# Expert sums in slices, reordered seam work, a layer norm on ScalarE: an audio tower on one core

### Which function is being tuned?

```python
# 64 clips of 10240 samples
h = relu(cnorm(conv0(x)))            # 128 channels, 2048 steps
h = relu(cnorm(conv1(h)))            # 512 steps
h = relu(cnorm(conv2(h)))            # 256
f = relu(cnorm(conv3(h))).T          # 128 steps x 128 channels a clip
z = gelu(gelu(f @ w1 + b1) @ w2 + b2)            # hidden 512
imp = sigmoid(z @ w3 + b3) + 1e-5; imp = imp / sum(imp) * 64
cs = cumsum(imp)                                 # places of 64 pooled steps
wmat = differences of relu(cs - arange(64))      # pooling weights
h = relu(cnorm(wmat.T @ f))
h = h + attention(layernorm(h))                  # 64 features, softmax over 128
# experts: one of 16 for each clip, two layers, and one shared expert
y = layernorm(h); y = relu(y @ Wi.T + bi)
for l in range(2):
    y = relu(y @ Ws[l].T + bs[l] + y @ Wr[l, e].T + br[l, e] + y)
out = h + y @ Wo.T + bo
```

### Which lines change?

GpSimd first adds the identity to the shared expert's two matrices (256 columns), and then the shared expert to four experts at a time, in eight instructions where there were two over 16 experts each and a third that added the identity to all 32 matrices. In the drain TensorE takes 20, 20 and 16 MLP pieces in steps 16, 17 and 18, where it took 18, 18 and 12, most of them behind the matmuls of the variances; ScalarE's GELUs for them are placed to match. In round 0 the importance's sum, sigmoid and cumulative sum move forward on VectorE and ScalarE. The layer norm ahead of the experts is no longer two-operand arithmetic of VectorE (minus mean, times inverse deviation) in four instructions a group; VectorE computes minus mean times inverse deviation in one 128x4 instruction, and ScalarE applies scale and bias in four.

```diff
@@ -183,7 +183,7 @@
                      ("bv", [P, 2, P], F32), ("bo", [P, D], F32), ("wi", [P, P], F32), ("wo", [P, D], F32),
                      ("LG", [B, KC, T3], F32), ("csT", [P, B, 2], F32), ("WM", [P, SLOTS, GS, D], F32),
                      ("FT", [P, W, GS, P], F32), ("st", [P, SLOTS, 3, GS, 6], F32), ("mv", [P, SLOTS, 3, GS, 2], F32),
-                     ("sd", [P, SLOTS, 3, 2, GS], F32), ("Xn", [P, SLOTS, 2, P], F32), ("H0", [P, SLOTS, GS, D], F32),
+                     ("sd", [P, SLOTS, 3, 3, GS], F32), ("Xn", [P, SLOTS, 2, P], F32), ("H0", [P, SLOTS, GS, D], F32),
                      ("Xa", [P, SLOTS, 2, GS, D], F32), ("imp", [B, T3], F32), ("impn", [B, T3], F32),
                      ("ones", [B, T3], F32), ("steps_between", [P, GS, 2, D], F32), ("cs_less_n", [P, 2 * GS, D + 1], F32),
                      ("cs", [B, T3 + 1], F32), ("isum", [B, 2], F32), ("iota", [P, D + 1], F32), ("route", [1, B], I32),
@@ -291,6 +291,7 @@
 
 
 TAIL_LOADS = 9
+SUMMED = 4
 
 
 class Signals:
@@ -649,9 +651,9 @@
             elif g == NG:
                 order = [gelu_ahead] * 3 + relus[:5] + [gelu_ahead] + relus[5:] + centres + [gelu_ahead]
             elif g == NG + 1:
-                order = [gelu_ahead] * 2 + relus[:2] + [gelu_ahead] * 2 + relus[2:] + centres + [gelu_ahead]
+                order = [gelu_ahead] * 3 + relus[:2] + [gelu_ahead] + relus[2:] + centres + [gelu_ahead]
             else:
-                order = relus
+                order = [gelu_ahead] * 3 + relus
             for work in order:
                 work()
@@ -1030,11 +1032,11 @@
             if conv1_on:
                 conv1(g, 0, fills(0))
             if g >= NG:
-                pull(ahead_steps, 2)
+                pull(ahead_steps, 0 if g == NG else 2)
             if has(g, "batch"):
                 variances(g - 1, 1 - par)
             if g >= NG:
-                pull(ahead_steps, 10)
+                pull(ahead_steps, 15 if g == NG else 14)
             if conv1_on:
                 conv1(g, 1, fills(1))
                 conv1(g, 2, fills(2))
@@ -1050,20 +1052,20 @@
             elif conv1_on:
                 pull(ahead_steps, 2)
                 conv3(g, {2: spread_next, 10: spread_next})
-                pull(ahead_steps, 1)
                 conv2(g, 0, {})
                 pull(ahead_steps, 1)
                 conv2(g, 1, {})
+                pull(ahead_steps, 1)
             elif g == NG:
                 for pieces in (0, 1, 1, 1, 1):
                     spread_next()
                     pull(ahead_steps, pieces)
                 conv3(g, {4: spread_next, 8: spread_next})
-                pull(ahead_steps, 2)
+                pull(ahead_steps, 1)
                 conv2(g, 0, {})
                 conv2(g, 1, {})
             elif g == NG + 1:
-                for pieces in (0, 3, 3):
+                for pieces in (0, 2, 2):
                     spread_next()
                     pull(ahead_steps, pieces)
                 conv3(g, {})
@@ -1241,13 +1243,15 @@
 
     def gpsimd(pool):
         pool.wait_ge(tail_loaded, 16 * TAIL_LOADS)
+        mats = wsh[:, :, 0:P]
+        nc.gpsimd.tensor_tensor(mats, mats, ident[:, :].unsqueeze(1).broadcast_to([P, 2, P]), ALU.add)\
+            .then_inc(tail_summed, 1)
+        pool.wait_ge(tail_summed, 1)
         for part in range(2):
-            shared_part = wsh[:, part, :].unsqueeze(1).broadcast_to([P, NE, EW])
-            nc.gpsimd.tensor_tensor(wx[:, part], wx[:, part], shared_part, ALU.add).then_inc(tail_summed, 1)
-        pool.wait_ge(tail_summed, 2)
-        mats = wx[:, :, :, 0:P].rearrange("p l e h -> p (l e) h")
-        nc.gpsimd.tensor_tensor(mats, mats, ident[:, :].unsqueeze(1).broadcast_to([P, 2 * NE, P]), ALU.add)\
-            .then_inc(tail_summed, 1)
+            shared_part = wsh[:, part, :].unsqueeze(1).broadcast_to([P, SUMMED, EW])
+            for e in range(0, NE, SUMMED):
+                some = wx[:, part, e:e + SUMMED, :]
+                nc.gpsimd.tensor_tensor(some, some, shared_part, ALU.add).then_inc(tail_summed, 1)
         pool.wait_ge(imp_in, 32)
         pool.wait_ge(half.ready, 2)
         for q in range(SLOTS):
@@ -1447,7 +1452,7 @@
 
     rounds = range(-LAG["front"], ROUNDS + 1)
     def sync(sp):
-        sp.wait_ge(tail_summed, 3)
+        sp.wait_ge(tail_summed, 1 + 2 * NE // SUMMED)
         sp.wait_ge(s.logit_sums, NG)
 
         def fetch(q):
@@ -1531,6 +1536,14 @@
                                            scale=D ** -0.5, bias=mx[:, q % S, 1, c:c + 1])
             ins.then_inc(probs_ready, 1)
 
+        def layer_norm_second(q):
+            act.wait_ge(shifted, q + 1)
+            until(act, norm_turned[2], q - S + 1)
+            for c in range(GS):
+                ins = nc.scalar.activation(Xa[:, q % S, 1, c, :], H1[:, q % S, c, :], ACT.Identity,
+                                           scale=sd[:, q % S, 2, 1, c:c + 1], bias=sd[:, q % S, 2, 2, c:c + 1])
+            ins.then_inc(normed[2], 1)
+
         def probs_t(q):
             act.wait_ge(probs_turned, q + 1)
             until(act, attended, q - S + 1)
@@ -1560,6 +1573,8 @@
             for q in groups(k, "first"):
                 first(q)
                 yield
+            if k == 0:
+                importance_sigmoid(nc, act, half, sb)
             for q in groups(k, "experts"):
                 hidden0(q)
                 yield
@@ -1578,8 +1593,10 @@
             for q in groups(k, "first"):
                 queries_keys(q)
                 yield
+            for q in groups(k, "second"):
+                layer_norm_second(q)
+                yield
             if k == 0:
-                importance_sigmoid(nc, act, half, sb)
                 importance_out(nc, act, half, sb, bank[W:2 * W])
 
     def vector(dve):
@@ -1652,6 +1669,12 @@
                                               sd[:, q % S, 1 + i, 1, c:c + 1], ALU.subtract, ALU.mult)
             ins.then_inc(normed[1 + i], 1)
 
+        def less_mean(q):
+            dve.wait_ge(invroot[2], q + 1)
+            until(dve, normed[2], q - S + 1)
+            nc.vector.scalar_tensor_tensor(sd[:, q % S, 2, 2, :], mv[:, q % S, 2, :, 0], -1.0, sd[:, q % S, 2, 1, :],
+                                           ALU.mult, ALU.mult).then_inc(shifted, 1)
+
         def moments_second(q):
             moments_of(2, GS, lambda j: H1[:, q % S, j, :], h1_ready, 1.0, q)
@@ -1669,6 +1692,8 @@
             for q in groups(k, "front"):
                 features(q)
                 yield
+            if k == 0:
+                importance_add(nc, dve, half, sb, s)
             for q in groups(k, "first"):
                 moments_first(q)
                 yield
@@ -1679,7 +1704,7 @@
                 layer_norm(0, H0, q)
                 yield
             if k == 0:
-                importance_add(nc, dve, half, sb, s)
+                importance_cumulate(nc, dve, half, sb)
             for q in groups(k, "second"):
                 residual(q)
                 yield
@@ -1693,13 +1718,11 @@
                 outputs(q)
                 yield
             for q in groups(k, "second"):
-                layer_norm(1, H1, q)
+                less_mean(q)
                 yield
             for q in groups(k, "first"):
                 values(q)
                 yield
-            if k == 0:
-                importance_cumulate(nc, dve, half, sb)
 
     def tensor(pe):
         def turn_features(q):
```

More of the change, by code:

```diff
@@ L399, in __init__ @@
         self.out_done = sem("out_done")
+        self.shifted = sem("shifted")
         self.o_ready = sem("o_ready")
@@ L1434, in pool_attend_experts @@
     half, S = halves[1], SLOTS
+    shifted = s.shifted
     def front_bank(q):
```

### What did one profiled run look like?

The page is one execution under the profiler, slowest core; times in us unless marked ns, Lnnn a source line. Parts: engine busy times, 40 slices in busy tenths (PEclk is TensorE's granted clock), DMA queues, the critical chain, the costliest instruction groups (busy, mean ns, idle before and its releaser), DMA issues.

```text
span 1203.0 us, 16284 instructions
## 1 busy us (share of the span) xinstructions
PE 1080.7 (90%) x5159; PEld 814.9 (68%) x5178; DVE 801.0 (67%) x1786; ACT 625.0 (52%) x1163; POOL 306.4 (25%) x758
## 2 busy tenths in 40 slices
PE   5754999999999999999999987885999999499897
PEld 4643677777777777777677665664777777378686
DVE  5996367667766677667766786646334563789983
ACT  2433455566656665566656665542334333366565
POOL 1454221222122221212222210005000522446641
PEclk9556999999999999999999999997999999889998
DMA  3453111101111211101111100011000000211222
GB/s 127 136 170 115 37 28 28 37 22 28 25 37 28 71 28 28 31 25 28 28 37 28 28 1 1 0 51 42 1 1 1 1 2 1 71 37 54 77 63 59
DMA packets 46356, 48.44 MB, mean 40 GB/s; under 512 B 14811, under 2 KB 43518, under 8 KB 43646
## 3 DMA queue, kind: packets, MB, share of 16 engines
q1 hardware_dynamic: 40626, 29.96, 8.0%
q0 software_dynamic: 5120, 17.31, 6.0%
q10 hardware_dynamic: 524, 0.12, 0.0%
HBM read 25.14 MB, written 13.63 MB: 32 GB/s over the span
## 4 chain that ended last, share of the span: by engine, by line
PE 67%; DVE 21%; ACT 5%; issue 4%; DMA 1%; POOL 1%; ACTq 0%; another core or an unknown queue 0%; DVEq 0%; POOLq 0%
PE bank L937 26%; PE bank L1363 16%; PE bank L961 11%; PE bank L919 5%; DVE Xa L1651 3%; PE bank L986 3%; DVE A L759 2%; PE bank L997 2%; DVE st L1589 2%; DVE ps L728 2%; PE bank L1376 1%; DVE A L1319 1%; DVE red L715 1%; DVE mv L1593 1%; DVE rr L827 1%
## 5 line engine op out<-in xcount | busy, mean ns | idle before, releaser
L937 PE MATMUL bank<-A,wc 128*128 128x512 f32 x1536 | 413.7, 406 | 0.0
L937 PEld LDWEIGHTS bank<-A,wc 128*128 128x128 f32 x1536 | 292.4, 190 | 74.1 <-ACT sq L583 11.7
L759 DVE SCALAR_TENSOR_TENSOR A<-bank,A 128x512 fp32r<-128x512 f32 x256 | 171.7, 682 | 139.5 <-ACT A L570 139.2
L570 ACT ACTIVATE A<-bank 128x512 fp32r<-128x512 f32 x256 | 149.8, 599 | 133.0 <-PE bank L919 128.5
L1363 PE MATMUL bank<-A,R 128*128 128x512 f32 x768 | 189.2, 400 | 19.8 <-DVE A L1321 15.2
L1363 PEld LDWEIGHTS bank<-A,R 128*128 128x128 f32 x768 | 146.5, 192 | 52.0 <-DVE A L1321 12.5
L961 PE MATMUL bank<-A,wc 128*128 128x512 f32 x576 | 155.5, 409 | 1.4 <-DVE A L790 1.4
L581 ACT ACTIVATE Y<-bank,bc 128x512 f32<-128x512 f32 x112 | 77.0, 688 | 123.4 <-PE bank L937 88.3
L919 PE MATMUL bank<-R,W 128*128 128x512 f32 x256 | 107.3, 422 | 33.0 <-DMA R<-scratch 25.3
L961 PEld LDWEIGHTS bank<-A,wc 128*128 128x128 f32 x576 | 109.6, 190 | 26.6 <-DVE A L790 2.3
L1275 ACT ACTIVATE Y<-bank,cols 128x512 f32<-128x512 f32 x64 | 44.0, 688 | 137.3 <-PE bank L1363 137.1
(11 more groups left out here) (160 smaller groups left out, 1440.1 us busy)
## 6 DMA issues: line engine op xcount, KB each, us to landing
scratch<-S SPq DMA_DIRECT2D x44, 256.0 KB, 2.2
R<-scratch POOLq DMA_DIRECT2D x64, 176.0 KB, 3.3
GW<-wx SPq DMA_DIRECT2D x64, 129.0 KB, 2.2
R<-scratch POOLq DMA_DIRECT2D x64, 88.0 KB, 3.6
xs<-in_xpad SPq DMA_DIRECT2D x1, 2562.5 KB, 9.8
wx<-in_wr SPq DMA_DIRECT2D x1, 2064.0 KB
out<-O SPq DMA_DIRECT2D x16, 128.0 KB, 2.1
wraw<-in_wconv SPq DMA_DIRECT2D x1, 1024.0 KB, 5.0
```

Source lines behind the costliest of these rows:

```text
L570: nc.scalar.activation(A0[:, slot, 0, r, 1:T1 + 1], P0[r % 2][:, :], ACT.Relu).then_inc(h0_high, 1)
L759: nc.vector.scalar_tensor_tensor(A0[:, slot, 1, r, 1:T1 + 1], P0[r % 2][:, :], 0.0, A0[:, slot, 0, r, 1:T1 + 1].bitcast(F32), ALU.max, ALU ...
L937: mm = nc.tensor.matmul(CONV[s % 2][:, :], wc1[:, w, tap, :], A0[:, s % 2, x, r, o:o + T1], start=(n == 0), stop=(n == 23))
```

### How long did it take before?

| what | value |
|---|---|
| median of three runs | 1205.38 us (1205.25 to 1208.02) |
| profiled execution, time and span | 1204.8 us, 1203.0 us |
| TensorE matmul busy over the span | 1080.7 us (90%) |
| VectorE, ScalarE, GpSimd busy | 801.0, 625.0, 306.4 us |
| granted TensorE clock over the span | 0.944 |
| 820 to 840 us: TensorE, VectorE, GpSimd busy; granted clock | 7.93, 16.70, 14.64 us; 0.66 |
| 1040 to 1060 us: TensorE, VectorE, ScalarE, GpSimd busy; granted clock | 9.10, 14.29, 6.79, 9.75 us; 0.66 |
| 1080 to 1100 us: TensorE, VectorE, ScalarE, GpSimd busy; granted clock | 18.11, 19.16, 11.78, 13.87 us; 1.00 |

### What happened to the run time?

Faster: a run takes 3.2% less time than it did.

| | before | after |
|---|---|---|
| median | 1205.59 us (four runs, 1205.25 to 1208.02) | 1167.47 us (four runs, 1166.41 to 1169.23) |
| ratio | | 0.9681, 95% interval 0.9664 to 0.9699 |
| profiled execution, time and span | 1204.8, 1203.0 us | 1169.23, 1167.4 us |
| TensorE matmul busy | 1080.7 us (90%) | 1077.6 us (92%) |
| VectorE, ScalarE, GpSimd busy | 801.0, 625.0, 306.4 us | 766.5, 644.9, 299.1 us |

38.1 us are gone by the medians, 35.6 us by the two profiled spans. TensorE's work is the same (5159 matmuls in both). The two traces can be laid side by side at marks that both have: the matmuls of the variances, the rows of logits of the MLP (8 matmuls into one bank), and the scores of each round (16 matmuls of 64x128). Times are the start of each mark.

A forecast was written before the change was run, and what follows sets the result against it. TensorE was taken to bound the kernel, so its idle time counts: expert sums 12 us (11 and 1), importance 7, norm 9 and drain 4 sum to 32 us off, giving 1173 us, range 1162 to 1186 us.

The forecast's parts named there:

- the expert sums: Between MLP logits: VectorE waits for one GpSimd slice at most; 11 us off, and 1 more for matmuls at the lowered clock.
- the drain: Last normalisation and the two steps before it: more MLP pieces fill TensorE's idle time, some meeting unfinished GELUs; 4 us off.
- the importance: Round 0: the cumulative sum comes before TensorE's 10.8 us wait, but the experts' layer norm takes some back; 7 us off.
- the norm: Layer norm ahead of the experts, moved to ScalarE: under 2 us a round over five or six rounds; 9 us off.
- a rest of the stall: At the expert sums: of TensorE's 12.07 us standstill, only 11 us were taken off.
- the clock: At the expert sums: 1 us off for matmuls that ran at the lowered clock, 0.66 in that stretch.
- perhaps 2 us: Rounds: what ScalarE, busy for 11.78 of 20 us, gets more by taking the experts' layer norm.
- The warning in the prediction: Drain: pieces moved ahead stop TensorE for ScalarE's GELUs; part of the slower case, about 1212 us, chance of slower 0.02.
- The sum of logits: Round 0: moved early, it waits for a DMA and holds all VectorE work; part of the slower case, about 1212 us.

### Why was the prediction right in the whole, and where its terms were off?

The prediction was 1173 us (1162 to 1186); the time is 1167.47 us. It came out faster for the reasons given. Of its four terms two were too small, the expert sums a little and the drain by far, and two were too big, the importance and the norm.

The expert sums were to give 12 us, on the ground that VectorE waits for one GpSimd instruction at a time. They gave 14.2 us in their stretch. Right: with the old sums put back into the new kernel (1175.37 us, 7.9 us more) a subtraction was caught for 8.59 us and TensorE waited 5.6 us; with the new sums alone in the old kernel (1195.96 us) the stretch with the sums, between two rows of logits, fell from 29.19 to 15.64 us; and with two long instructions in place of the eight a cast and a subtraction lasted 4.41 and 4.63 us. The Trainium skill, page "SBUF — State Buffer", section "Who interferes with whom", says that where a VectorE instruction uses the pair of ports that it shares with GpSimd, whichever of the two issues first has the pair for its whole instruction, and the other fully blocks. The trace agrees: VectorE's 8.35 us cast beside an 8.45 us GpSimd instruction, and 1.43 to 1.58 us beside slices of 1.3 us (10.57 / 8). The term was low by what the prediction left over for a rest of the stall (1 us, measured none) and by the clock (1 us, measured 14.20 - 12.07 = 2.1 us).

The drain, the last steps of the convolutions with MLP pieces between them, was to give 4 us. It gave 10.7 us in the trace (110.93 us for 121.62), and with its old order put back the kernel took 1179.23 us, 11.8 us more. This is the step that failed: the term was less than half of what came. The prediction went by TensorE's waits before the last normalisation (4.26 us) and in the two steps before it, and took off for GELUs that aren't ready. Those waits, for the inverse deviations, were 9.2 us, and all of them went. Together with the splits that conv2 waits for, and with the GELUs that pieces wait for now, they went from 10.6 to 5.1 us, so this part gave 5.5 us. What it put at nothing were 6.5 us of other waits in steps 15 and 16, where pieces stood ahead of work that they could have hidden behind: one between conv3 and the first half of conv2, two before the variances of step 16. With these moved back, the waits up to these variances are 2.9 us, 3.6 us less, and the variances begin 37.65 us after those of step 15 (729.06 - 691.41), not 44.01 us (733.83 - 689.82); in part because two pieces now come behind them. All waits of the stretch fell from 17.1 to 8.0 us. The 1.6 us left of the 10.7 us fit a better clock: the granted clock over the stretch was 0.96 before and is 0.98 now, and the same matmuls were busy for 104.4 us before and for 102.6 us now.

The importance in round 0 was to give 7 us, less than TensorE's wait of 10.8 us, as the experts' norm would take part of it back. It gave 5.72 us up to the scores of round 2; with the importance alone put back where it was that way was 5.8 us longer, and the kernel took 1173.51 us, 6.0 us more. Right in kind: 10.8 us of wait and then a round of 20.5 us became no wait and a round of 22.99 us. What took it back is the norm that was named: TensorE waits 3.46 us there for ScalarE, whose eight instructions of the norm end at 1024.80 us, and for the copies of the cumulative sum behind them, which end at 1024.96 us. With the norm on VectorE it waited 2.38 and 2.29 us in the same round. TensorE waits for the copies even before it takes up the first of the two groups, whose half of the norm was done about 1.4 us earlier (an estimate, half of 2.76 us). What it would save to put the copies ahead of the norm, no run shows.

The norm on ScalarE was to give 9 us, as VectorE's 4.14 us beside the pooling weights go and TensorE allows under 2 us a round, over five or six rounds. Only four rounds gained in full: they went from 20.68 to 18.59 us each, 8.37 us in all. From the scores of round 0 to those of round 2 this norm gave 0.4 us, and the two last parts, in which GpSimd makes no pooling weights, got 1.8 us longer: ScalarE takes 2.76 us for what VectorE does in 1.88 us when nothing holds it. Putting this norm back on VectorE cost 7.5 us (1174.93 us). The term was 1.5 us too big, because the prediction counted more rounds that gain, and none that lose. It had also set "perhaps 2 us" for ScalarE's eight instructions. And the 12.8 us that it read as waits for such norms hold both norms of a round, as they share a line: 2.3 us of them fall in round 0, where only the first norm runs, and TensorE still waits 7.2 us for ScalarE's norm and 3.0 us for VectorE's. The Trainium skill, page "ScalarE: Activation LUTs", section "What ACT_TABLE_LOAD costs", puts an activation with immediate operands at 186 ns plus 0.833 ns a column, each per-partition operand at 93 ns more, and the overlap of two in a row at 93 ns. By it one of 64 columns with scale and bias takes 425 ns and eight take 2.75 us, an estimate; the trace agrees with 2.76 us.

By the profiled runs the gain is 35.6 us (38.1 us by the medians), and its main causes are the expert sums (14.2 us, about half for the removed instruction, half for the slices) and the drain (10.7 us), then the norm (6.6 us net) and the importance (5.7 us), less 1.6 us by which the profiled run reached the drain later. The parts don't simply add: in their own stretch the old sums cost 14.2 us with the old drain and 7.3 us with the new one, where other VectorE instructions stood beside them.

The warning in the prediction, that the pieces moved ahead would wait for GELUs, came true for 3.3 us, and the variances of step 16 wait 2.2 us for ScalarE's squares, which they did not before. The sum of logits held VectorE not at all: it began at 1006.98 us, 0.05 us behind its memset.

### What carries over to other kernels?

A VectorE instruction that GpSimd catches waits for the whole GpSimd instruction: look for VectorE instructions that last exactly as long as a GpSimd one, cut the GpSimd work into pieces shorter than the slack of the chain behind VectorE, and do first what shrinks it (an identity added to the two shared matrices, not to all 32 of the experts). When filler work is placed on a busy engine, look at what each piece itself waits for: a piece that isn't ready delays all that stands behind it, and a wait for a filler's input is as much a gap as the wait that it was to fill. Moving work off an engine that is held up by another pays only in the rounds in which it is held up; cost the rest of the rounds too.

### What did the runs show of the hardware?

- Back-to-back GpSimd instructions let VectorE in between them, about one instruction for each: beside slices of 1.19 to 1.66 us the casts took 1.42 and 1.43 us and the subtractions 1.58 us, one behind the other. GpSimd pays too: the eight slices took 10.57 us in one kernel and 11.21 us in another, where 8.61 us did for the same 4128 columns in two instructions.
- A VectorE instruction with one of its two inputs in PSUM was not held: the sixteen additions of the values (128x256) took 0.41 to 0.43 us each in the kernel before, in rounds with pooling weights beside them and without. A norm's instruction with its data in SBUF (128x64) took 0.30 to 1.13 us there.
- The same drain, instruction for instruction and with the same waits (16.6 to 17.3 us), took 121.62, 121.21, 123.95 and 125.49 us in four kernels, at mean granted clocks of 0.96, 0.96, 0.93 and 0.92. Why the clock differed is open. The new drain took 110.93, 110.84, 110.87 and 110.83 us, at 0.98 in all four. With fewer pauses the time was not only shorter but also steadier in these traces.
